# Softplus ratio from exp(+|r|) in two VectorE operations, with all call lists reordered

**Trace summary.** The page is one execution under the profiler, slowest core; times in us unless marked ns, Lnnn a source line. Parts: engine busy times, 40 slices in busy tenths (PEclk is TensorE's granted clock), DMA queues, the critical chain, the costliest instruction groups (busy, mean ns, idle before and its releaser), DMA issues.

```text
span 100.8 us, 2188 instructions; the slowest of 8 cores (100.2 to 100.8 us)
## 1 busy us (share of the span) xinstructions
PE 95.2 (94%) x764; PEld 86.7 (86%) x764; DVE 77.3 (77%) x204; ACT 65.6 (65%) x129; POOL 40.4 (40%) x53
## 2 busy tenths in 40 slices
PE   5999989999999999999969999999999999999980
PEld 3768978999999999999946889799858999999980
DVE  0458995876685899999998999999998476955251
ACT  5225999996378998599994698675959002278300
POOL 7020405399239202999900465289007731000000
PEclk9999999999999999999999999999999999999999
DMA  2999998300000000000000000000000000030002
GB/s 35 217 239 333 323 274 264 131 0 0 0 3 10 0 0 0 0 0 7 0 0 0 0 3 7 0 0 3 0 0 7 0 0 0 7 104 0 0 27 77
DMA packets 2720, 5.21 MB, mean 52 GB/s; under 512 B 275, under 2 KB 1427, under 8 KB 2710
## 3 DMA queue, kind: packets, MB, share of 16 engines
q1 hardware_dynamic: 2710, 5.08, 17.5%
HBM read 4.56 MB, written 0.52 MB: 50 GB/s over the span
## 4 chain that ended last, share of the span: by engine, by line
PE 69%; ACT 9%; DVE 7%; DMA 7%; issue 4%; SPq 2%; DVEq 0%
PE bank L267 45%; PE bank L955 7%; DMA stage_ab<-in_wa 7%; PE bank L905 4%; PE bank L441 2%; PE bank L543 2%; PE bank L901 2%; DVE acc L628 2%; ACT hidf L511 2%; ACT L641 1%; PE bank L780 1%; ACT stage_ab L641 1%; ACT wb_hi L309 1%; DVE decay L805 1%; PE bank L795 1%
## 5 line engine op out<-in xcount | busy, mean ns | idle before, releaser
L267 PE MATMUL bank<-wb_hi,hid_hi 128*128 128x256 f32 x64 | 18.2, 284 | 0.0
L511 ACT ACTIVATE hidf<-bank,stage_ab 128x256 f32<-128x256 f32 x32 | 13.4, 473 | 7.3 <-PE bank L267 7.0
L267 PE MATMUL bank<-wb_lo,hid_hi 128*128 128x256 f32 x64 | 17.9, 280 | 0.0
L267 PE MATMUL bank<-wb_hi,hid_lo 128*128 128x256 f32 x64 | 17.9, 279 | 0.0
L628 DVE SCALAR_TENSOR_TENSOR acc<-bank,stage_ab,acc 128x255 f32<-128x255 f32 (+5 forms) x30 | 13.7, 472 | 2.2 <-ACT acc L612 1.8
L524 DVE TENSOR_TENSOR hid_lo<-hidf,hid_hi 128x512 fp32r<-128x512 f32 x14 | 10.1, 730 | 5.7 <-ACT hid_hi L518 5.7
L267 PE MATMUL bank<-xt_hi,wa_hi 128*128 128x256 f32 x64 | 13.0, 284 | 0.0
L267 PE MATMUL bank<-xt_lo,wa_hi 128*128 128x256 f32 x64 | 12.9, 283 | 0.0
L267 PE MATMUL bank<-xt_hi,wa_lo 128*128 128x256 f32 x64 | 12.7, 279 | 0.0
L267 PEld LDWEIGHTS bank<-wb_hi,hid_hi 128*128 128x128 f32 x64 | 12.0, 188 | 0.0
L267 PEld LDWEIGHTS bank<-wb_lo,hid_hi 128*128 128x128 f32 x64 | 12.0, 188 | 0.0
(11 more groups left out here) (132 smaller groups left out, 229.6 us busy)
## 6 DMA issues: line engine op xcount, KB each, us to landing
stage_ab<-in_wb SPq DMA_DIRECT2D x2, 512.0 KB, 7.9
stage_ab<-in_wa SPq DMA_DIRECT2D x3, 256.0 KB, 6.8
stage_io<-in_win SPq DMA_DIRECT2D x1, 640.0 KB, 10.3
X<-in_x SPq DMA_DIRECT2D x2, 256.0 KB, 4.6
stage_io<-in_win SPq DMA_DIRECT2D x2, 256.0 KB, 11.6
stage_io<-in_wout SPq DMA_DIRECT2D x1, 512.0 KB, 12.2
out<-X SPq DMA_DIRECT2D x4, 128.0 KB, 1.9
stage_ab<-in_wa SPq DMA_DIRECT2D x1, 284.5 KB, 3.2
```

The lines of the kernel that those rows point to most:

```text
L267: ins = pe.matmul(dst, lhs(a, k), rhs(b, k), start=begin and n == 0, stop=end and n == len(passes) - 1)
L511: ins = a.activation(hidf[n % 2][:, m, :], src[:, m * SEQ:(m + 1) * SEQ], func, bias=prm[:, Q_B0 + 2 * p + m:Q_B0 + 2 * p + m + 1])
```

**Timings so far.**

| what | value |
|---|---|
| device time, median of 3 | 102.78 us |
| device time of the profiled execution | 102.53 us |
| span of its slowest core | 100.8 us |
| TensorE (PE) busy | 95.2 us, 94% |
| VectorE (DVE) busy | 77.3 us, 77% |
| ScalarE (ACT) busy | 65.6 us, 65% |
| GpSimd (POOL) busy | 40.4 us, 40% |
| granted TensorE clock, mean of this core | 0.996 |
| TensorE share of the chain that ended last | 69% |

**Task.**

```python
x = x + 0.5 * ffn(layernorm(x))      # experts 256 -> 512 -> 256, gelu or relu, chosen by argmax
x = x + mixer(layernorm(x))
x = x + 0.5 * ffn(layernorm(x))
# inside mixer, 8 heads of 64, state of 16:
dt = softplus(dt + dt_bias)          # b x l x 8
dA = exp(dt * -exp(A_log))
h  = h * dA_t + (dt_t * x_t) B_t     # scan over 256 steps
y  = h C_t + D_skip * x, gated by silu(gate), rms-normed, times W_out
```

**Change tried.** The exponential is taken of +|r|. The ratio e/(2+e) with e = exp(-|r|) was an add, a reciprocal and a multiply; now it is min-and-add (capped at 1e38, plus 0.5) and a reciprocal, which gives twice the old ratio, and the series' coefficients absorb the factor. So each sequence has 12 steps in place of 13. The PSUM banks are assigned anew and the call lists of all compute engines are reordered. The diff, cut to its core:

```diff
+E_HIGH = 1e38
...
 PSUM_FILLS = [
-    [("T", 0), ("L1", 0, 1), ("WG",), ("BC", 0), ("DEC", 0, 0, 1), ("PX", 0, 0), ("G", 1, 0), ("O", 0, 0),
-     ("DEC", 1, 0, 1), ("L1", 2, 0), ("L1", 3, 0), ("L1", 3, 2), ("L2", 3, 1, 0)],
-    [("L1", 0, 0), ("T", 1), ("L1", 1, 0), ("L2", 0, 0, 1), ("L2", 1, 0, 0), ("L2", 1, 0, 1), ("G", 0, 0),
-     ("CPT", 0), ("X", 1, 1), ("T", 4)],
-    [("L1", 0, 2), ("L2", 0, 0, 0), ("L2", 0, 1, 1), ("L1", 1, 3), ("X", 0, 0), ("DEC", 0, 1, 0), ("DT", 1),
-     ("DEC", 0, 0, 0), ("Y", 0, 0), ("SB", 1), ("SUM", 1), ("DEC", 1, 1, 0), ("Y", 1, 0), ("L2", 2, 1, 0),
-     ("L1", 3, 1), ("L2", 3, 0, 0)],
-    [("L1", 0, 3), ("L1", 1, 1), ("L2", 1, 1, 0), ("SB", 0), ("CPT", 1), ("Y", 1, 1), ("MS", 1, 0), ("MS", 1, 1),
-     ("L2", 2, 1, 1), ("L1", 3, 3), ("L2", 3, 0, 1)],
-    [("L2", 0, 1, 0), ("L1", 1, 2), ("T", 2), ("DT", 0), ("L2", 1, 1, 1), ("X", 0, 1), ("BC", 1), ("HP", 0),
-     ("Y", 0, 1), ("MS", 0, 0), ("G", 1, 1), ("PX", 1, 1)],
-    [("SUM", 0), ("DEC", 0, 1, 1), ("PX", 0, 1), ("PX", 1, 0), ("L1", 2, 2), ("O", 1, 0), ("L2", 2, 0, 1),
-     ("L2", 3, 1, 1)],
-    [("T", 3), ("X", 1, 0), ("MS", 0, 1), ("DEC", 1, 0, 0), ("L1", 2, 3), ("O", 1, 1), ("L2", 2, 0, 0)],
-    [("G", 0, 1), ("O", 0, 1), ("DEC", 1, 1, 1), ("L1", 2, 1), ("HP", 1), ("T", 5)],
+    [("T", 0), ("L1", 0, 1), ("L1", 0, 3), ("BC", 0), ("X", 0, 1), ("PX", 0, 0), ("HP", 0), ("G", 1, 0), ("G", 1, 1),
+     ("T", 4)],
+    [("L1", 0, 0), ("L1", 0, 2), ("L1", 1, 0), ("L2", 0, 1, 1), ("L1", 1, 2), ("DT", 0), ("L2", 1, 0, 1),
+     ("DEC", 0, 1, 0), ("DT", 1), ("PX", 0, 1), ("Y", 0, 1), ("SUM", 1)],
+    [("WG",), ("L2", 0, 0, 1), ("T", 2), ("X", 0, 0), ("X", 1, 1), ("PX", 1, 0), ("CPT", 1), ("Y", 1, 1),
+     ("O", 1, 1), ("L2", 2, 0, 0), ("L1", 3, 3)],
+    [("T", 1), ("L2", 0, 0, 0), ("L2", 1, 0, 0), ("SUM", 0), ("DEC", 0, 0, 1), ("G", 0, 1), ("CPT", 0), ("Y", 0, 0),
+     ("O", 0, 0), ("DEC", 1, 0, 0), ("L1", 2, 1), ("L1", 3, 0), ("L1", 3, 2), ("L2", 3, 1, 0)],
+    [("L1", 1, 1), ("L2", 1, 1, 0), ("G", 0, 0), ("DEC", 0, 1, 1), ("DEC", 1, 0, 1), ("PX", 1, 1), ("T", 5),
+     ("L1", 3, 1)],
+    [("L2", 0, 1, 0), ("L1", 1, 3), ("L2", 1, 1, 1), ("DEC", 0, 0, 0), ("T", 3), ("X", 1, 0), ("MS", 0, 1),
+     ("SB", 1), ("L1", 2, 0), ("HP", 1), ("L1", 2, 3), ("MS", 1, 0), ("MS", 1, 1), ("L2", 2, 1, 1), ("L2", 3, 0, 1)],
+    [("SB", 0), ("BC", 1), ("MS", 0, 0), ("O", 0, 1), ("DEC", 1, 1, 1), ("L1", 2, 2), ("O", 1, 0), ("L2", 2, 0, 1)],
+    [("DEC", 1, 1, 0), ("Y", 1, 0), ("L2", 2, 1, 0), ("L2", 3, 0, 0), ("L2", 3, 1, 1)],
...
         def act_e(a, s):
             _, av, _, _, _, _, e, _ = row(s)
             a.wait_ge(dt["av"], s + 1)
-            a.activation(e, av, ACT.Exp, scale=-1.0).then_inc(dt["e"], 1)
-
-
-
-        SERIES = artanh_series(5)
-        DT_STEPS = 8 + len(SERIES)
+            a.activation(e, av, ACT.Exp).then_inc(dt["e"], 1)
+
+
+
+        SERIES = [c / 2 ** (2 * k + 1) for k, c in enumerate(artanh_series(5))]
+        SERIES_STEPS = len(SERIES) + 3
+        DT_STEPS = SERIES_STEPS + 4
+
+        def dt_stepped(eng, s, n):
+            if n:
+                eng.wait_ge(dt["step"], s * DT_STEPS + n)
+            else:
+                eng.wait_ge(dt["e"], s + 1)
 
         def dve_dt_step(v, s, n):
+
+            dt_stepped(v, s, n)
             r, a, p, r2, dtt, ratio, e = (row(s)[i] for i in (0, 1, 2, 3, 5, 7, 6))
-            if n:
-                v.wait_ge(dt["step"], s * DT_STEPS + n)
-            else:
-                v.wait_ge(dt["e"], s + 1)
             top = len(SERIES) - 1
             if n == 0:
-                ins = v.tensor_scalar(ratio, e, 2.0, None, ALU.add)
+                ins = v.tensor_scalar(ratio, e, E_HIGH, 0.5, ALU.min, ALU.add)
             elif n == 1:
                 ins = v.reciprocal(ratio, ratio)
             elif n == 2:
-                ins = v.tensor_tensor(ratio, ratio, e, ALU.mult)
+                ins = v.tensor_tensor(r2, ratio, ratio, ALU.mult)
             elif n == 3:
-                ins = v.tensor_tensor(r2, ratio, ratio, ALU.mult)
-            elif n == 4:
                 ins = v.tensor_scalar(p, r2, SERIES[top], None, ALU.mult)
-            elif n < 4 + top:
-                ins = v.scalar_tensor_tensor(out=p, in0=p, scalar=SERIES[top - (n - 4)], in1=r2, op0=ALU.add, op1=ALU.mult)
-            elif n == 4 + top:
+            elif n < 3 + top:
+                ins = v.scalar_tensor_tensor(out=p, in0=p, scalar=SERIES[top - (n - 3)], in1=r2, op0=ALU.add, op1=ALU.mult)
+            elif n == 3 + top:
                 ins = v.scalar_tensor_tensor(out=p, in0=p, scalar=SERIES[0], in1=ratio, op0=ALU.add, op1=ALU.mult)
-            elif n == 5 + top:
+            elif n == SERIES_STEPS:
                 ins = v.scalar_tensor_tensor(out=dtt, in0=r, scalar=0.0, in1=p, op0=ALU.max, op1=ALU.add)
-            elif n == 6 + top:
+            elif n == SERIES_STEPS + 1:
                 v.wait_ge(dt["eA"], 1)
                 ins = v.tensor_tensor(by_head(a), by_head(dtt), per_head(eA[:, 2 * NH:3 * NH]), ALU.mult)
-            elif n == 7 + top:
+            elif n == SERIES_STEPS + 2:
                 ins = v.scalar_tensor_tensor(out=by_head(a), in0=by_head(a), scalar=FAST,
                                              in1=per_head(eA[:, 3 * NH:4 * NH]), op0=ALU.min, op1=ALU.mult)
             else:
...
         @block.tensor
         def _(pe):
-            for n in range(0, 23):
+            for n in range(0, 22):
                 pe_warm(pe, n)
             pe_turn(pe, 0)
-            for n in range(23, 32):
+            for n in range(22, 32):
                 pe_warm(pe, n)
             pe_first(pe, 0, 0)
             pe_first(pe, 0, 1)
             pe_first(pe, 0, 2)
+            pe_gate_rows(pe)
             pe_turn(pe, 1)
             pe_first(pe, 0, 3)
-            pe_gate_rows(pe)
-            pe_second(pe, 0, 1, 0)
+            pe_first(pe, 1, 1)
             pe_first(pe, 1, 0)
             pe_second(pe, 0, 0, 0)
+            pe_second(pe, 0, 1, 0)
             pe_second(pe, 0, 1, 1)
             pe_second(pe, 0, 0, 1)
-            pe_first(pe, 1, 1)
             pe_second(pe, 0, 0, 2)
             pe_second(pe, 0, 0, 3)
             pe_second(pe, 0, 1, 2)
             pe_second(pe, 0, 1, 3)
+            pe_first(pe, 1, 3)
...
-            pe_decay(pe, 0, 1, 0)
             pe_turn(pe, 3)
-            pe_decay(pe, 0, 1, 1)
             pe_pair(pe, 0, 'G', 1)
             pe_bcdt(pe, 1)
             pe_pair(pe, 1, 'X', 0)
+            pe_px(pe, 0, 0)
             pe_dt(pe, 1)
-            pe_px(pe, 0, 0)
+            pe_cpt(pe, 0)
+            pe_decay(pe, 0, 1, 1)
             pe_px(pe, 0, 1)
-            pe_decay(pe, 0, 0, 0)
-            pe_cpt(pe, 0)
-            pe_pair(pe, 1, 'G', 0)
-            pe_pair(pe, 1, 'X', 1)
             pe_state(pe, 0)
             pe_y(pe, 0, 0)
+            pe_pair(pe, 1, 'X', 1)
+            pe_pair(pe, 1, 'G', 0)
             pe_y(pe, 0, 1)
+            pe_ms(pe, 0, 0)
             pe_out(pe, 0, 0)
-            pe_ms(pe, 0, 0)
-            pe_bc(pe, 1)
             pe_out(pe, 0, 1)
             pe_ms(pe, 0, 1)
+            pe_pair(pe, 1, 'G', 1)
+            pe_bc(pe, 1)
+            pe_decay(pe, 1, 1, 1)
+            pe_decay(pe, 1, 0, 0)
             pe_sums(pe, 1)
-            pe_pair(pe, 1, 'G', 1)
-            pe_decay(pe, 1, 1, 1)
-            pe_decay(pe, 1, 1, 0)
             pe_decay(pe, 1, 0, 1)
-            pe_decay(pe, 1, 0, 0)
             pe_turn(pe, 4)
             pe_px(pe, 1, 0)
+            pe_decay(pe, 1, 1, 0)
             pe_px(pe, 1, 1)
+            pe_first(pe, 2, 0)
+            pe_first(pe, 2, 1)
+            pe_first(pe, 2, 2)
             pe_cpt(pe, 1)
-            pe_first(pe, 2, 0)
-            pe_first(pe, 2, 2)
-            pe_first(pe, 2, 1)
-            pe_first(pe, 2, 3)
             pe_state(pe, 1)
             pe_y(pe, 1, 0)
+            pe_first(pe, 2, 3)
             pe_y(pe, 1, 1)
             pe_out(pe, 1, 0)
+            pe_ms(pe, 1, 0)
             pe_out(pe, 1, 1)
...
             act_warm(a)
+            act_ident4(a)
             act_wa_hi(a, 0)
             act_xt_hi(a, 0)
             act_wa_hi(a, 1)
             act_wa_hi(a, 2)
-            act_ident4(a)
+            act_hidden(a, 0, 0)
             act_wa_hi(a, 3)
-            act_hidden(a, 0, 0)
             act_bias_hi(a)
+            act_hidden_hi(a, 0, 0)
+            act_hidden(a, 0, 1)
+            act_hidden_hi(a, 0, 1)
+            act_xt_hi(a, 1)
             act_wb_hi(a, 0)
-            act_hidden_hi(a, 0, 0)
             act_wb_hi(a, 1)
-            act_hidden(a, 0, 1)
-            act_xt_hi(a, 1)
+            act_hidden(a, 0, 2)
+            act_hidden_hi(a, 0, 2)
             act_wb_hi(a, 2)
-            act_hidden(a, 0, 2)
...
-            act_hidden_hi(a, 1, 1)
             act_hidden(a, 1, 2)
-            act_xt_hi(a, 2)
             act_hidden_hi(a, 1, 2)
+            act_dt_rows(a, 0)
+            act_conv(a, 0, 0)
```

(213 more changed lines are left out.)

27 lines of the change are left out of this document (12 added, 15 removed).

**Estimate beforehand.** TensorE was taken to bound the kernel. Gains of 0.8 us in the mixer and 0.15 us at the start, less a 0.3 us allowance, gave about 0.65 us: 102.1 us, range 101.3 to 102.9 us.

**After the run.** Faster: a run takes 1.2% less time than it did.

| | before | after |
|---|---|---|
| slowest core, median | 102.71 us | 101.69 us (101.48 to 103.06) |
| ratio after / before, 95% interval | | 0.9884 (0.9835 to 0.9932) |
| profiled execution: its time, span of its slowest core | 102.53, 100.8 us | 101.79, 100.1 us |
| TensorE, VectorE, ScalarE, GpSimd busy | 95.2, 77.3, 65.6, 40.4 us | 95.2, 74.9, 64.7, 38.5 us |

A forecast was written before the change was run, and what follows sets the result against it.

The forecast's parts named there:

- Fixed TensorE work, so only its waits can shrink: Whole kernel: TensorE is 94% busy and the change removes no matmul, so any gain must come from its waits.
- The removed multiply is worth nothing: VectorE softplus: one 0.17 us operation less per sequence, 0.34 us in all, counted as zero by itself.
- TensorE's waits of 0.46 us ahead of the first sequence's state product and 0.38 us ahead of its first output go: Mixer: a new bank order and an earlier matrix tile were to return 0.8 us of these two waits.
- the 0.84 us: Mixer: the waits of 0.46 and 0.38 us together, of which 0.8 us was expected back.
- The third wait: Mixer's end: 0.23 us for the next transposition's normed input, with nothing sure expected back.
- The start, 0.15 us back: First layer: the old 0.30 us wait goes, a shared bank costs 0.15 us, leaving 0.15 us gained.
- the old 0.30 us: Start: TensorE's wait in the kernel before, expected to go as the gate row and ScalarE's identity copy move.
- An allowance of 0.3 us for new waits: Whole kernel: 0.3 us taken off the summed gain for new waits of 0.2 to 0.4 us each.
- The feared one: Second sequence: late decay tiles bring two or three 0.4 us waits, giving 103.1 us; slower by over 0.2%: chance 0.18.

**Why the prediction came out right, and where its steps were wrong.**

**The measured outcome.** The kernel went from 102.71 to 101.69 us, ratio 0.9884 (0.9835 to 0.9932); forecast were 102.1 us and a range of 101.3 to 102.9 us. Main cause: TensorE, which bounds the kernel, stopped waiting. Between its first first-layer product and its last instruction its waits fell from 1.32 to 0.12 us on the average core, and that stretch shortened by 1.10 us. The parts are told apart by a typical core (the median of the 8 cores' spans, averaged over a kernel's executions). With the new lists and banks but the old softplus it gained 0.74 us; with the new softplus but the old lists 0.20 us; with both, 1.14 and 1.16 us in two sessions.

**Fixed TensorE work, so only its waits can shrink: right.** Busy time stayed at 95.2 us and its share of the chain rose from 69% to 86%.

**The removed multiply is worth nothing: wrong, and the step that failed.** The prediction counted it as zero because no softplus step directly preceded a listed wait. Alone it brought 0.20 us, of which the traces place 0.08 us, in the wait ahead of the state product. Put back into the new lists it cost about 0.4 us (0.74 against 1.15 us), and the trace shows where: VectorE works its list in order, and ahead of the second gated output there is no slack left, so that the second product with the output weights waits about 0.5 us more. The operation's own 0.17 us is the smaller part; the operation behind it started while GpSimd was adding squares and took 0.70 us, not 0.17. An operation of an ordered queue is paid for by whoever waits for something further down that queue, and a wait in the list before names only the last item.

**TensorE's waits of 0.46 us ahead of the first sequence's state product and 0.38 us ahead of its first output go: right in size, the reason only half of it.** They are gone from every core. The prediction credited a new bank for the state, already read by then, and VectorE's earlier matrix tile. With the matrix tile made earlier in the kernel before, and the state's bank moved (though to one that is read later than the new kernel's), a typical core gained 0.03 us. The matrix wait of 0.38 us came back one product later as 0.39 us for the state tile; the 0.35 us left of the state product's wait belong to the bank of that run and say nothing of the new kernel's. So for the matrix tile the reason falls short, and for the bank it is neither shown nor refuted. What the new order does besides is to put 24 projection products, 2.9 us of TensorE, between the first sequence's two outputs. With that work put back ahead of them TensorE waited 1.44 us for the second scaled input, which the new VectorE list makes late, and 0.61 us for the sums of squares. So VectorE's new order needs the work that covers its later tiles. Whether that cover would do without the new order, and how much of the 0.84 us either brings, isn't shown.

**The third wait, 0.23 us for the normed input of the next transposition, counted as staying: wrong, too careful.** It went, on all 8 cores. In the kernel before the two halves of the mixer's final update ran on VectorE at 61.28 and 61.71 us, after all softplus steps; now they run at 58.63 us, ahead of the last step, and 59.99 us, and the transposition at 63.06 us follows without a gap. That fits VectorE's order as the cause, which no run tried by itself.

**The start, 0.15 us back: mis-sized, and different from core to core.** The prediction took the activation to end at 11.22 us and the third first-layer product, now in the first one's bank, to wait 0.15 us. On the profiled core the weight block that ScalarE converts ahead of that activation landed later (converted from 10.31 us, before from 9.86 us), the activation ended at 11.67 us and the wait was 0.73 us: with the old 0.30 us gone, a loss of 0.43 us. On six of the eight cores it was 0, since their blocks were converted from 9.6 us or sooner. With the products in banks of their own no core waited.

**An allowance of 0.3 us for new waits: not needed on a typical core.** The trace after shows no idle TensorE above 0.06 us from 12 us on, on any core. The feared one, late decays of the second sequence, didn't come: their exponential ran at 59.88 us and TensorE took them up at 61.21 us with no gap.

So the sum was closer than its terms, and in part by luck. On the profiled core the waits went down by 0.84 + 0.23 - 0.43 = 0.64 us, and its span by 0.7 us (100.8 to 100.1 us). The forecast of 0.65 us came to the same by leaving out the 0.23 us, taking the start as a gain and an allowance off. On a typical core it is 0.84 + 0.23 us and some 0.1 us at the start, 1.1 to 1.2 us, and the removed multiply is no term of its own in it but one of the things that this closing of all waits depends on.

In another session the slowest core gained nothing (0.9986, 0.9960 to 1.0012) although a typical one gained 1.14 us: in 9 of 10 executions one core ran 0.9 us or more longer, in the profiled one after a 1.91 us wait for its input and some 3 us at half clock. The last session gave 0.9910 (0.9870 to 0.9950).

**What to carry to other kernels.**

When a saturated engine has a few short waits for in-order engines, don't price a removed operation by whether it stands directly before a wait: follow the waited-for item's queue backwards, and count every operation in it as on the path. Moving a tile earlier only pays if the next tile that the same engine needs is covered too, so put independent work between two dependent consumers. Test such a fix by itself, since the wait may just move one product on, and with the very bank and place that the new kernel uses, since another bank brings a wait of its own. Compare the median core as well as the slowest when eight cores load at once, and look at the weight-load row too, because merged matmul rows hide waits.

**What the runs showed of the hardware.**

- In one kernel TensorE's waits came with a loss beyond their length. With 2.05 us of waits in the mixer, the granted clock then fell to 0.81 on six of eight cores, at 61 to 62 us in core 0, and stayed there; with those waits closed, the same work on all eight cores ran at 1.00 in the profiled execution. That it follows these waits rests on 5 of 5 executions against 3 of about 150, one of the 3 in a kernel without them; what in them sets it off wasn't tried. Of its two levels the clock's 0.81 is neither. The Trainium skill, page "TensorE: Matmul & The Clock Gate", section "Seeing it yourself", tells of a peak-current limiter at 13/16 that takes a whole die once three of its cores run dense matmuls. The trace agrees with the level, and the second die fell as a whole. It doesn't agree with the rest: the kernel after keeps eight dense cores at 1.00, and of the first die cores 0 and 1 had a mean of 0.92 while 2 and 3 had 1.00.
- At the start a core fell to 0.50 after 1.91 us without a matmul, and another kept 1.00 after 1.85 us. In two other runs one core each took nearly twice as long for its dummy matmuls (2.34 us for 10, beside 1.25 us on another core), and was slow already ahead of a wait of 1.04 or 1.10 us, with the clock recorded at 1.00. So the length of a wait doesn't tell which core slows. Whether the record misses a lower clock there, or something else slowed them, isn't shown.
- VectorE operations stretch while GpSimd works: the 128x16 square took 0.70 us beside GpSimd's addition and 0.17 us without it, and the 128x512 matrix product 1.36 us beside GpSimd's own and 0.67 us without. The Trainium skill, page "SBUF — State Buffer", section "Who interferes with whom", says that a VectorE instruction with two SBUF inputs and a GpSimd instruction that reads SBUF exclude each other, the second waiting until the first is done. By that rule, the trace agrees: GpSimd's addition ran from 52.84 to 53.56 us and the square, begun at 52.90 us, ended at 53.60 us. The order decides here too: where VectorE's matrix product began first, at 46.66 us in the kernel after, it kept its 0.67 us, and GpSimd's, begun at 46.89 us, took 1.57 us, not 1.30.
